# Layer 1's scans over two states at once, with the second state's past added by GpSimd

### What is the reference?

```python
delta = softplus(dt @ Wdt.T + dt_bias)
def step(state, xs):
    d_t, B_t, C_t, u_t = xs
    dA = exp(d_t[..., None] * A)
    state = dA * state + (d_t * u_t)[..., None] * B_t[:, None, :]
    y_t = einsum('bdn,bn->bd', state, C_t)
    return state, y_t
_, ys = scan(step, 0, xs)              # over time
y = swapaxes(ys, 0, 1) + u * D_param
y = y * silu(gate)
return y @ W_out.T
```

### What was edited?

Two states, side by side in PSUM and in dBu, are scanned by one instruction of 1024 elements. At the seam the second state must not go on from the first: ScalarE writes zero to the first column of every odd state's decay, so the scan restarts there. With a past, the first state of a pair takes it as the scan's initial value; the second's is brought in by GpSimd, which multiplies the decay of the first column (decay0, a further ScalarE instruction a tile) by the state (carry) and adds it to the first column of the odd states in dBu, after each quarter's product. In units without a past ScalarE, not VectorE, copies the last column of each pair to the state, before it overwrites the banks.

```diff
                     m = K * DT + j
                     pool.wait_ge(s_delta, m + 1)
                     nc.gpsimd.tensor_tensor(du[:, par, :], delta[:, par, :], tile(u, j), ALU.mult).then_inc(s_du, 1)
+                    if K % 2:
+                        pool.wait_ge(s_decay0, m - (K // 2 + 1) * DT + 1)
+                        pool.wait_ge(s_dBu, m * 4)
+                        nc.gpsimd.tensor_tensor(carry[:, par, :], decay0[:, par, :], tile(state, j), ALU.mult)\
+                            .then_inc(s_carry, 1)
                     pool.wait_ge(s_du, m + 1)
                     for q in range(4):
                         if q == 0 and early >= 1:
                             fold(j - 1, 2)
                         if q >= 2:
                             fold(j, q - 2)
-                        pool.wait_ge(s_scan, m * NS + (q * 4 + 4))
+                        pool.wait_ge(s_scan, m * 8 + (q * 2 + 2))
                         nc.gpsimd.tensor_tensor(dBu[:, q % 2, :, :], du[:, par, :].unsqueeze(1).to_broadcast([P, 4, BANK]),
-                                                rep[:, 4 * q:4 * q + 4, :], ALU.mult).then_inc(s_dBu, 1)
+                                                rep[:, 4 * q:4 * q + 4, :], ALU.mult)\
+                            .then_inc(s_raw_dBu if K % 2 else s_dBu, 1)
+                        if K % 2:
+                            odd_m = m - (K // 2 + 1) * DT
+                            if q == 0:
+                                pool.wait_ge(s_carry, odd_m + 1)
+                            pool.wait_ge(s_raw_dBu, odd_m * 4 + (q + 1))
+                            heads = dBu[:, q % 2, 1::2, 0:1].rearrange("p n a -> p (n a)")
+                            nc.gpsimd.tensor_tensor(heads, heads, carry[:, par, 4 * q + 1:4 * q + 4:2], ALU.add)\
+                                .then_inc(s_dBu, 1)
...
+                def keep_state(j, p):
+                    h2 = ps[:, HB + 2 * (p % 2):HB + 2 * (p % 2) + 2, :]
+                    nc.scalar.activation(state[:, bass.ds(j, 1), 2 * p:2 * p + 2],
+                                         h2[:, :, BANK - 1:BANK].rearrange("p n a -> p a n"), ACT.Copy)\
+                        .then_inc(s_state, 1)
                 def decays(j, par, half, early, last, K=K, more=more):
                     m = K * DT + j
                     act.wait_ge(s_delta, m + 1)
+                    if K % 2:
+                        odd_m = m - (K // 2 + 1) * DT
+                        if not isinstance(j, int) or odd_m >= 2:
+                            act.wait_ge(s_carry, odd_m - 1)
                     for n in range(NS):
+                        start = n % 2
                         if n % 2 == 0:
                             act.wait_ge(s_g, m * 8 + (n // 2 + 1))
-                        nc.scalar.activation(ps[:, HB + n % 4, :], delta[:, par, :], ACT.Exp, scale=column(j, A_0 + n))\
-                            .then_inc(s_dA, 1)
+                            if K % 2 == 0 and (early >= 1 or n >= 4):
+                                keep_state(j if n >= 4 else j - 1, (n // 2 - 2) % 8)
+                                act.wait_ge(s_state, (m - K // 2 * DT) * 8 + (n // 2 - 1))
+                        if start:
+                            nc.scalar.activation(ps[:, HB + n % 4, 0:1], zero[:], ACT.Copy)
+                        nc.scalar.activation(ps[:, HB + n % 4, start:], delta[:, par, start:], ACT.Exp,
+                                             scale=column(j, A_0 + n)).then_inc(s_dA, 1)
+                        if n == 1 and K % 2:
+                            nc.scalar.activation(decay0[:, par, :], cols[:, bass.ds(j, 1), A_0:A_0 + NS]
+                                                 .rearrange("p a n -> p (a n)"), ACT.Exp, scale=delta[:, par, 0:1])\
+                                .then_inc(s_decay0, 1)
...
+                    if K % 2 == 0:
+                        act.wait_ge(s_g, K * DT * 8 + DT * 8 + 2)
+                        keep_state(DT - 1, 6)
+                        keep_state(DT - 1, 7)
...
-            dve.sem_inc(s_scan, 8)
+            dve.sem_inc(s_scan, 4)
...
+                if hf:
+                    dve.wait_ge(s_state, (K // 2 + 1) * DT * 8)
...
-                    def scan(n):
-                        dve.wait_ge(s_dA, m * NS + (n + 1))
-                        if n % 4 == 0:
-                            dve.wait_ge(s_dBu, m * 4 + (n // 4 + 1))
-                        init = state[:, bass.ds(j, 1), n:n + 1].rearrange("p a n -> p (a n)") if hf else 0.0
-                        nc.vector.tensor_tensor_scan(ps[:, HB + n % 4, :], ps[:, HB + n % 4, :],
-                                                     dBu[:, (n // 4) % 2, n % 4, :], init, ALU.mult, ALU.add)\
-                            .then_inc(s_scan, 1)
+                    def scan_pair(p):
+                        dve.wait_ge(s_dA, m * NS + (2 * p + 2))
+                        if p % 2 == 0:
+                            dve.wait_ge(s_dBu, m * 4 + (p // 2 + 1))
+                        h2 = ps[:, HB + 2 * (p % 2):HB + 2 * (p % 2) + 2, :].rearrange("p n t -> p (n t)")
+                        b2 = dBu[:, (p // 2) % 2, 2 * (p % 2):2 * (p % 2) + 2, :].rearrange("p n t -> p (n t)")
+                        past = state[:, bass.ds(j, 1), 2 * p:2 * p + 1].rearrange("p a n -> p (a n)") if hf else 0.0
+                        nc.vector.tensor_tensor_scan(h2, h2, b2, past, ALU.mult, ALU.add).then_inc(s_scan, 1)
                     for p in range(8):
-                        scan(2 * p)
-                        scan(2 * p + 1)
+                        scan_pair(p)
                         if p == 1 and early >= 1:
                             finish_y(K, j - 1)
@@ -1480,11 +1534,8 @@
                             make_delta(K, j + 1, 1 - par)
                         dve.wait_ge(s_sum, m * 8 + (ORDER_Y.index((p + 4) % 8) + 1 + (8 if p >= 4 else 0)))
-                        dve.wait_ge(s_scan, m * NS + (2 * p + 2 + 8))
+                        dve.wait_ge(s_scan, m * 8 + (p + 1 + 4))
                         h2 = ps[:, HB + 2 * (p % 2):HB + 2 * (p % 2) + 2, :]
-                        if hf == 0:
-                            nc.vector.tensor_copy(state[:, bass.ds(j, 1), 2 * p:2 * p + 2],
-                                                  h2[:, :, BANK - 1:BANK].rearrange("p n a -> p a n"))
                         tt_(g[:, p % 4, :, :], h2, rep[:, NS + 2 * p:NS + 2 * p + 2, :], ALU.mult).then_inc(s_g, 1)
                 for j in range(4):
                     scan_tile(j, j % 2, j, False)
```

More of the change, by code:

```diff
@@ L690, in layer1 @@
         eps6 = sb("l1_eps6", [P, 1])
+        zero = sb("l1_zero", [P, 1])
+        decay0 = sb("l1_decay0", [P, 2, NS])
+        carry = sb("l1_carry", [P, 2, NS])
         rlen = sb("l1_rlen", [SSM, 1])
@@ L800, in layer1 @@
         s_scan = sem("scan")
+        s_state = sem("state")
+        s_decay0 = sem("decay0")
+        s_carry = sem("carry")
+        s_raw_dBu = sem("dBu_raw")
         s_g = sem("g_s")
@@ L939, in _ @@
             nc.gpsimd.memset(eps6[:], RMS_EPS).then_inc(s_const, 1)
+            nc.gpsimd.memset(zero[:], 0.0).then_inc(s_const, 1)
             nc.gpsimd.memset(block1[:], 0.0).then_inc(s_const, 1)
-            pool.wait_ge(s_const, 5)
+            pool.wait_ge(s_const, 6)
             for r0, r1, n in ((0, DT_RANK, DT_RANK), (B_ROW, C_ROW, NS), (C_ROW, SSM, NS)):
@@ L950, in _ @@
                 pool.wait_ge(s_repd, K * NS + NS // 2)
+                if K % 2:
+                    pool.wait_ge(s_state, (K // 2 + 1) * DT * 8)
                 def gated(j, K=K):
@@ L986, in _ @@
             pe.sem_inc(s_sum, 8)
-            pe.wait_ge(s_const, 11)
+            pe.wait_ge(s_const, 12)
             def transposes(t, src, x_done):
@@ L1107, in scan_banks_free @@
                 def scan_banks_free(t, K=K, more=more):
+                    if t == 0 and K % 2 == 0:
+                        pe.wait_ge(s_state, (K // 2 + 1) * DT * 8)
                     if t == YB // 2:
@@ L1149, in _ @@
         def _(act):
-            act.wait_ge(s_const, 11)
+            act.wait_ge(s_const, 12)
             act.wait_ge(s_w, 16 * 2)
@@ L1346, in _ @@
         def _(dve):
-            dve.sem_inc(s_scan, 8)
+            dve.sem_inc(s_scan, 4)
             dve.sem_inc(s_g, 2)
             dve.sem_inc(s_yt, 1)
-            dve.wait_ge(s_const, 11)
+            dve.wait_ge(s_const, 12)
             dve.wait_ge(s_w, 16 * 2)
```

### What did one profiled run look like?

The page is one execution under the profiler, slowest core; times in us unless marked ns, Lnnn a source line. Parts: engine busy times, 40 slices in busy tenths (PEclk is TensorE's granted clock), DMA queues, the critical chain, the costliest instruction groups (busy, mean ns, idle before and its releaser), DMA issues.

```text
span 3832.7 us, 30860 instructions
## 1 busy us (share of the span) xinstructions
PE 3090.5 (81%) x8572; PEld 1626.5 (42%) x8572; DVE 2815.3 (73%) x3248; ACT 1536.0 (40%) x2418; POOL 1707.7 (45%) x710
## 2 busy tenths in 40 slices
PE   3688768889788889988888898888889986656687
PEld 1334333468333333753333356533333762222265
DVE  5556474244599999359999964699999359999934
ACT  2222313033455555325555533355555324444321
POOL 4032230000277776006777720377776008778800
PEclk9798888989799999998999999899999987777798
DMA  5031110023011111511111133111111510000042
GB/s 219 1 104 55 55 60 11 34 94 104 33 37 42 42 48 42 191 58 51 43 42 42 42 107 122 68 43 42 42 42 45 177 64 7 9 9 12 9 148 85
DMA packets 82142, 237.80 MB, mean 62 GB/s; under 512 B 10182, under 2 KB 18944, under 8 KB 81920
## 3 DMA queue, kind: packets, MB, share of 16 engines
q1 hardware_dynamic: 72832, 203.10, 15.6%
q0 software_dynamic: 9216, 33.56, 2.6%
HBM read 203.06 MB, written 33.55 MB: 62 GB/s over the span
## 4 chain that ended last, share of the span: by engine, by line
DVE 38%; PE 25%; issue 11%; ACT 3%; DVEq 2%; POOL 0%; DMA 0%; ACTq 0%; POOLq 0%; SPq 0%
DVE l_ps L1467 28%; PE l_ps L1103 14%; PE l_ps L1001 8%; DVE l_g L1488 7%; PE l_ps L1086 1%; PE l_ps L1014 1%; DVE l_state L1486 1%; PE l_ps L995 1%; ACT l_ps L1274 1%; DVE l_stats L1357 0%; DVE l_xl L1408 0%; ACT L1279 0%; ACT L1209 0%; DVEq L1483 0%; DVEq L1467 0%
## 5 line engine op out<-in xcount | busy, mean ns | idle before, releaser
L975 POOL TENSOR_TENSOR l_dBu<-l_s,l_rep 128x2048 f32<-128x2048 f32 x256 | 1159.3, 4529 | 202.7 <-DVE l_ps L1467 202.4
L1086 PE MATMUL l_ps<-l_g,l_ident 128*128 128x512 f32 x1664 | 913.5, 687 | 379.0 <-DVE l_g L1488 379.0
L1274 ACT ACTIVATE l_ps<-l_s,l_cols 128x512 f32<-128x512 f32 x1024 | 677.2, 683 | 906.3 <-DVE l_g L1488 893.5
L1014 PE MATMUL l_ps<-l_xT,l_ring 128*128 128x512 f32 x1536 | 713.6, 604 | 19.1 <-ACT l_u L1209 19.1
L1086 PEld LDWEIGHTS l_ps<-l_g,l_ident 128*128 128x128 f32 x1664 | 337.6, 214 | 919.6 <-DVE l_g L1488 529.6
L1488 DVE TENSOR_TENSOR l_g<-l_ps,l_rep 128x1024 f32<-128x1024 f32 x512 | 623.0, 1217 | 9.8 <-DVE l_ps L1467 0.5
L1467 DVE TENSOR_TENSOR_SCAN l_ps<-l_ps,l_state,l_dBu 128x512 f32<-128x512 f32 x512 | 629.1, 1274 | 0.2
L1467 DVE TENSOR_TENSOR_SCAN l_ps<-l_ps,l_dBu 128x512 f32<-128x512 f32 x512 | 597.5, 1212 | 0.2
L1014 PEld LDWEIGHTS l_ps<-l_xT,l_ring 128*128 128x128 f32 x1536 | 296.3, 195 | 418.8 <-issue 375.4
L967 POOL TENSOR_TENSOR l_s<-l_s,l_u 128x512 f32<-128x512 f32 x64 | 81.7, 1276 | 860.0 <-DVE l_rep L1454 860.0
L960 POOL TENSOR_TENSOR l_g<-l_g 128x512 f32<-128x512 f32 x192 | 243.8, 1270 | 16.5 <-POOL l_s L967 9.6
(11 more groups left out here) (198 smaller groups left out, 3939.5 us busy)
## 6 DMA issues: line engine op xcount, KB each, us to landing
l_ring<-in_w_in SPq DMA_DIRECT2D x128, 512.0 KB, 3.5
l_w_out_rows<-in_w_out SPq DMA_DIRECT2D x64, 512.0 KB, 3.8
gated_y<-l_u SPq DMA_DIRECT2D x64, 256.0 KB, 2.0
l_yr<-gated_y SPq DMA_DIRECT2D x64, 256.0 KB, 2.7
l_g<-in_scales SPq DMA_DIRECT2D x32, 512.0 KB, 4.0
residual<-l_H SPq DMA_DIRECT2D x16, 512.0 KB, 2.6
l_s<-residual SPq DMA_DIRECT2D x16, 512.0 KB, 4.5
l_H<-residual SPq DMA_DIRECT2D x16, 512.0 KB, 5.3
```

Of the source, the lines that this page charges most:

```text
L975: nc.gpsimd.tensor_tensor(dBu[:, q % 2, :, :], du[:, par, :].unsqueeze(1).to_broadcast([P, 4, BANK]), rep[:, 4 * q:4 * q + 4, :], ALU.mult ...
L1014: ins = nc.tensor.matmul(ps[:, bank, :], ring[:, slot, P * k:P * k + P], xT[:, k, :], start=(k == 0), stop=(k == KT - 1))
L1086: ins = nc.tensor.matmul(ps[:, YB, :], ident[:], g[:, p % 4, n, :], start=(at_ == 0 and n == 0), stop=(at_ == 7 and n == 1))
L1274: nc.scalar.activation(ps[:, HB + n % 4, :], delta[:, par, :], ACT.Exp, scale=column(j, A_0 + n))\
```

### How long did it take before?

| | |
|---|---|
| time, median of 3 runs | 3831.93 us (3827.22 to 3835.64) |
| the profiled execution: own time, span | 3834.53 us, 3832.7 us |
| granted TensorE clock, mean | 0.91 |
| busy: TensorE, VectorE, ScalarE, GpSimd | 81%, 73%, 40%, 45% |
| chain that ended last: VectorE, TensorE, issue, ScalarE | 38%, 25%, 11%, 3% |
| of it the scans (L1467), the products g (L1488), the copies of the state (L1486) | 28%, 7%, 1% |
| two scans without a past, first start to last end | 2.33 us |
| a copy of the state to SBUF (L1486), 256 times | 151 ns median |

### What was expected?

The prediction took VectorE to bound the changed stage. Losses of 147 us (GpSimd's queue order) and 48 us (ScalarE's sixth exponential) less 74 us saved made 121 us slower: 3950 us, range 3885 to 4000.

### What happened to the run time?

New time over old: 1.0357, so slower.

| | before | after |
|---|---|---|
| time, median | 3833.78 us | 3970.97 us |
| ratio | | 1.0357, 95% interval 1.0345 to 1.037 |
| span of the profiled execution | 3832.7 us | 3970.2 us |

The median before is now that of four runs, with the three of the table further up among them. The change costs 137 us. First lines of the page after: busy time by engine, then the groups that answer to the earlier trace rows, with the exponentials and the products g (busy, mean ns of one, idle just before and what ended it).

The account below looks back on a forecast made before the run.

Parts of the forecast that it names:

- VectorE bounds the stage: Changed stage: layer 1's 1,024 scans show almost no idle time ahead of them, and everything else follows VectorE's pace.
- The queue's order makes each tile with a past 4.9 us late, 147 us in all: GpSimd's queue, with a past: waiting for decay0 before a tile's first product delays 30 tiles by 4.9 us, 147 us.
- ScalarE's sixth exponential comes 1.7 us late in 28 tiles without a past, 48 us: ScalarE, without a past: two fills and two kept states add 1.2 us, pair due 0.3 us sooner; 48 us.
- Two scans in one, and no copies on VectorE, save 74 us: VectorE: saves 1.0 us for each of 32 tiles with a past, 1.3 us for 32 without; 74 us.
- 121 us forecast: Whole kernel: net loss from 147 us and 48 us of lateness less 74 us saved.
- The other side, 3758 us if the product were early and ScalarE kept up: First quarter's product taken up early enough, ScalarE keeping up: only the 74 us count, 3758 us; chance of faster 0.08.

### Why was the prediction right?

It forecast 3950 us (3885 to 4000), slower; the kernel takes 3970.97 us. The main cause of the loss is one wait in GpSimd's queue. In the two units with a past (those that go on from the states of the unit before), GpSimd waits for decay0, the decays of a tile's first column, which ScalarE makes only behind the first two exponentials of a tile, before it starts the product of the tile's first quarter; that product of 4.5 us, which used to be done ahead, then lies between the last tile and the next. VectorE waits for it 32 times, 155.0 us in all. With that wait and the small carry (decay0 times the state) moved behind the product, and every instruction kept, the kernel took 3823.57 us; with one such wait put into the kernel before and no work added, it took 3963.23 us. So it is the order, and not the added work. Nearly the whole loss (133 us) lies in the units with a past and at their start; those without take 500.6 and 500.7 us, where they took 499.7 and 500.4, since what VectorE saves there it waits for ScalarE.

Point by point:

- *VectorE bounds the stage.* Right: with the wait and the carry moved behind the product, VectorE works for 487.8 of the 500.8 us that the scans of the first unit with a past take; in the changed kernel it was 487.8 of 564.0, the same work and 63 us more of idle time.
- *The queue's order makes each tile with a past 4.9 us late, 147 us in all.* Right in kind and nearly in size: 4.78 us in most tiles, 142.7 us in the 30 that were counted (the prediction's own times, 2127.3 less 2122.5, give 4.8). The first tile of each of the two units, which was left out, waits as well (6.16 and 6.17 us), so it is 155.0 us. What the prediction calls the gating product is g, the product with C.
- *ScalarE's sixth exponential comes 1.7 us late in 28 tiles without a past, 48 us.* The mechanism was right, the size too high: 28 waits, of 1.2 us each, 33.4 us. With the copies of the state given back to VectorE they fell to 13.0 us, so the copies made some 20 us of them.
- *Two scans in one, and no copies on VectorE, save 74 us.* This term was mis-sized most: 155.0 and 33.4 us of waits less the 137 us of loss leave 51 us. Of the 74 us the scans had 45 and the copies 29. The scans did become shorter nearly as estimated (0.11 us a pair with a past, some 0.04 without): with the pairing alone VectorE worked 38 us less. But g starts up to 0.11 us behind a single scan's end, where it followed the pair within 0.03 us, and with the pairing alone VectorE idled 6 us more behind its scans. Some 32 us are left. The copies were worth some 24 us: with them given back to VectorE it worked 17.5 us more and idled 6 us more. These parts add up to 56 us, 5 us over the 51, which is within the spread of the runs.
- The errors cancel in part: 121 us forecast, plus 8 for the waits for GpSimd, less 15 for ScalarE, plus 23 for the smaller saving, are the 137 measured (the last is had by difference, so the sum must close). That 121 lies so near is in part luck.
- *The other side, 3758 us if the product were early and ScalarE kept up.* With the product early the kernel took 3823.57 us, not 3758: the saving is some 55 us, and ScalarE does not keep up, so that waits of 44.7 us for its exponentials stay. The pairing alone, with no seam made good, gains 15 us (3819.00 us), so the change had little to win.

The Trainium skill, "DVE: opcode table, instruction layouts, handler registers and perf-mode slots", section "Datapath and trigger behaviour", says that the scan runs at half throughput, because its previous result is led back to an earlier stage, which costs cycles for each element. The trace agrees: 512 further elements in one scan cost 1.076 us (2288 less 1212 ns), 2.10 ns each, against 1.06 ns in elementwise operations (1219 ns for the 1024 elements of g, 674 ns for the 512 of delta). So a longer scan can win back only what an instruction costs in itself. "Vector Engine (DVE) Microarchitecture Reference", section "Measured stream behaviour on trn2", also of the Trainium skill, puts that at about 75 ns an instruction, for one- and two-source operations that queue. Here it was 0.04 to 0.11 us a pair of scans.

### What carries over to other kernels?

Before work is moved from a bound engine to one with slack, follow the order of the queue that takes it: a small operation that depends on the newest result, put ahead of a long one that depends on nothing new, turns work done ahead into work on the path. Place such a wait directly before the first instruction that needs it; here that moved 147 us. And price two short pipelined instructions from the start of the first to the end of the second before merging them: what a merge saves is what was not hidden already, here 2 to 5 in a hundred.

### What did the hardware show unexpectedly?

An initial value that is read from SBUF costs a scan some 61 ns at both lengths: 1274 against 1212 ns for 512 elements, 2349 against 2288 for 1024. A pair of scans needs two of them (2.46 against 2.33 us), the merged scan one, which accounts for most of why merging saves 0.11 us with a past and 0.04 without. And GpSimd's addition of 2 elements a partition takes 0.19 us, its product of 16 elements 0.22, where an addition of 512 takes 1.27: small operations there are cheap, and only their place in the queue was not.
